# A selective scan and expert layer: x projected two units ahead, half of the B steps made on VectorE, softplus in place, all pieces placed anew

**Profile.** How to read it: one execution, slowest core, us unless ns; L and a number is a source line. 1 busy time by engine, 2 the same in 40 slices (tenths; PEclk the granted TensorE clock), 3 DMA queues, 4 the chain that set the end, 5 groups by cost and what they waited for, 6 DMA issues and landing times. The chain is left out here.

```text
span 2378.0 us, 68478 instructions
## 1 busy us (share of the span) xinstructions
PE 2111.4 (89%) x26114; PEld 1270.0 (53%) x26114; DVE 1768.7 (74%) x2992; ACT 1835.2 (77%) x4074; POOL 1772.8 (75%) x1716
## 2 busy tenths in 40 slices
PE   6888989898989898989898989898989878899997
PEld 2454545454555554545455555555545544688864
DVE  2687878787878788787878787878786878555556
ACT  5787888888888879797979797978787875455537
POOL 2688787878686969696969787878787877476654
PEclk8899999999999999999999999999999999899999
DMA  2132333333333323333223232323222333796667
GB/s 92 55 95 89 103 90 95 98 93 93 96 94 93 99 89 96 93 91 92 91 83 99 75 113 79 104 89 100 92 91 93 89 108 98 229 278 213 197 195 265
DMA packets 159218, 269.19 MB, mean 113 GB/s; under 512 B 26536, under 2 KB 74284, under 8 KB 158510
## 3 DMA queue, kind: packets, MB, share of 16 engines
q1 hardware_dynamic: 143294, 220.01, 30.6%
q0 software_dynamic: 15600, 44.79, 5.4%
HBM read 206.27 MB, written 58.45 MB: 111 GB/s over the span
## 5 line engine op out<-in xcount | busy, mean ns | idle before, releaser
L574 POOL TENSOR_TENSOR hc<-h,c_rep 128x512 f32<-128x512 f32 x1024 | 1284.8, 1276 | 369.6 <-DVE h L1129 122.6
L1129 DVE TENSOR_TENSOR_SCAN h<-g_ps,carry,h 128x512 f32<-128x512 f32 x1024 | 1281.5, 1274 | 104.2 <-ACT h L646 79.8
L646 ACT ACTIVATE h<-dt,a_mat 128x512 f32<-128x512 f32 x1024 | 692.0, 712 | 17.4 <-POOL hc L574 16.4
L924 PEld LDWEIGHTS g_ps<-b_steps,x_conv_rows 64*64 64x64 f32 x16384 | 491.5, 137 | 331.4 <-issue 237.5
L924 PE MATMUL g_ps<-b_steps,x_conv_rows 64*64 64x128 f32 x16384 | 569.4, 278 | 74.2 <-DVE h L1129 67.8
L885 PE MATMUL y_ps<-hc,dg_inv 64*64 64x512 f32 x2048 | 525.3, 628 | 23.1 <-POOL hc L574 22.5
L886 PE MATMUL y_ps<-hc,dg_inv 64*64 64x512 f32 x2048 | 523.9, 628 | 0.0
L885 PEld LDWEIGHTS y_ps<-hc,dg_inv 64*64 64x64 f32 x2048 | 141.5, 139 | 261.3 <-issue 168.1
L662 ACT ACTIVATE b_steps<-steps_of,bc_tok 128x64 f32<-128x64 f32 x1024 | 255.9, 341 | 0.0
L1628 POOL DMA_INDIRECT y_planes<-gathered,home x144 | 138.5, 962 | 97.3 <-DVE gathered L2032 74.4
L1120 DVE TENSOR_TENSOR g_ps<-g_ps,minus_u 128x16 f32<-128x16 f32 x512 | 86.8, 170 | 129.8 <-PE g_ps L924 127.2
(11 more groups left out here) (277 smaller groups left out, 2893.1 us busy)
## 6 DMA issues: line engine op xcount, KB each, us to landing
c_rep<-bc_rows SPq DMA_DIRECT2D x512, 256.0 KB
gathered<-slot_rows SPq DMA_DIRECT2D x144, 129.5 KB
gathered<-y_planes SPq DMA_DIRECT2D x32, 512.0 KB, 7.7
x_t<-in_x_t SPq DMA_DIRECT2D x16, 512.0 KB, 3.6
x_tok<-in_x_tok SPq DMA_DIRECT2D x16, 512.0 KB, 4.1
out<-x_t SPq DMA_DIRECT2D x16, 512.0 KB, 2.9
x_t_rows<-y_gated SPq DMA_DIRECT2D x15, 512.0 KB, 3.0
x_t<-x_t_rows POOLq DMA_DIRECT2D x15, 512.0 KB, 5.2
```

What stands on the lines that cost most here:

```text
L574: nc.gpsimd.tensor_tensor(hc[:, at_all % HCS], h[:, at_all % SLOTS], c_rep[:, at % CS], ALU.mult).then_inc(hc_ready, 1)
L646: nc.scalar.activation(h[:, (ITEMS * u + m) % SLOTS], dt[:, c], ACT.Exp, scale=a_mat[:, c, s:s + 1]).then_inc(factor_ready, 1)
L924: one = nc.tensor.matmul(g_ps[some, e, r * T + k * P:r * T + (k + 1) * P], x_rows[rows, c, k, some], steps_of, start=True, stop=True)
L1129: nc.vector.tensor_tensor_scan(slot, du, slot, carry[:, batch(u), c, s:s + 1], ALU.add, ALU.mult).then_inc(scanned, 1)
```

**Starting point.**

- time, median of 3 runs: 2379.16 us (2376.68 to 2380.75)
- the profiled execution's own time: 2379.85 us
- its span: 2378.0 us
- granted TensorE clock, mean: 0.963
- TensorE busy: 2111.4 us (89%)
- VectorE busy: 1768.7 us (74%)
- ScalarE busy: 1835.2 us (77%)
- GpSimd busy: 1772.8 us (75%)
- DMA, mean: 113 GB/s

**Task.**

```python
xz = x @ in_proj_w.T + in_proj_b
x_in, z = jnp.split(xz, 2, axis=-1)
x_conv = silu(sum(x_pad[:, k:k + L, :] * conv_w[..., k] for k in range(4)) + conv_b)
x_dbl = x_conv @ x_proj_w.T                  # dt_low, Bm, Cm
dt = softplus(dt_low @ dt_proj_w.T + dt_proj_b)
def step(h, inp):                            # A < 0, one step a token
    xt, dtt, Bt, Ct = inp
    A_bar = exp(dtt[..., None] * A)
    B_bar = (A_bar - 1.0) / safe_A * Bt[:, None, :]
    h = A_bar * h + B_bar * xt[..., None]
    y = einsum('bds,bs->bd', h, Ct) + D * xt
    return (h, y)
y = ys * silu(z)
x1 = layernorm(x + y @ out_proj_w.T + out_proj_b)
out = layernorm(x1 + shared_mlp(x1) + weighted_top2_experts(x1))
```

**Modification.** The projection of x for unit u + 2 (pieces `X0` to `X3`) is done in the second half of unit u; before, unit u + 1's was done in the first half of unit u. Unit 0's is still done at the start. The raw token rows are loaded into a buffer of their own, `x_raw`, and added to the output projection into `x_tok`; before, they were loaded into `x_tok`. The softplus polynomial is worked out in `x_arg`, and `poly` is gone. `BY_SCALAR` lists the blocks of B steps that ScalarE makes with 8 small activations each; the others are made by VectorE with one operation each. All tables of places are changed.

```diff
--- before.py
+++ after.py
@@ -65,7 +65,7 @@
 HCS = 8
 CS = 6
 
-BY_SCALAR = (0, 1, 2, 3, 4, 5, 6, 7)
+BY_SCALAR = (2, 4, 6, 7)
 HALVES = (slice(0, HALF_ROWS), slice(HALF_ROWS, P))
 
 
@@ -200,11 +200,11 @@
 
         x_t = sb("x_t", [P, 2, KT, T])
         x_tok = kept.x_tok
+        x_raw = sb("x_raw", [P, TT, DM])
         x_in = kept.room[:, TAPS_ROOM:PARTS_ROOM].rearrange("p (c t) -> p c t", c=CH)
         x_conv = sb("x_conv", [P, 2, CH, T])
         dt = sb("dt", [P, CH, T])
         gate = sb("gate", [P, CH, T])
-        poly = sb("poly", [P, 2, T])
         square = sb("square", [P, 2, T])
         x_arg = sb("x_arg", [P, 2, T])
         low = sb("low", [RANK + 2 * NS, T])
@@ -304,49 +304,51 @@
 
 
 
-        PARTS = {"x": 2, "z": 2, "o": 4, "c": TAPS, "low": 4, "lg": TT}
-        NEXT = ["x0", "x1", "x2", "x3", "c0", "c1", "c2", "c3", "low", "bc", "e", "d0", "d1", "a0", "a1", "b0", "b1", "T0", "T1"]
+        PARTS = {"x": 2, "X": 2, "z": 2, "o": 4, "c": TAPS, "low": 4, "lg": TT}
+        FIRST = ["x0", "x1", "x2", "x3"]
+        AFTER_NEXT = ["X0", "X1", "X2", "X3"]
+        NEXT = ["c0", "c1", "c2", "c3", "low", "bc", "e", "d0", "d1", "a0", "a1", "b0", "b1", "T0", "T1"]
         OWN = ["d2", "d3", "a2", "a3", "b2", "b3", "T2", "T3", "r0", "r1", "r2", "r3", "z0", "z1", "z2", "z3"]
         FIRST_OF = ("c0", "c2", "d0", "d2", "r0", "r2")
         ROUTING = ["o0", "o1", "t0", "t1", "lg", "pf"]
-        PLACE = [("x0", 1), ("x1", 1), ("d2", 4), ("d3", 4), ("T2", 5), ("T3", 8), ("a2", 11), ("c0", 11), ("c1", 11), ("a3", 15),
-                 ("b2", 15), ("b3", 15), ("o0", 15), ("o1", 17), ("x2", 19), ("z1", 20), ("z2", 21), ("z0", 21), ("r0", 24), ("r1", 24),
-                 ("z3", 24), ("x3", 25), ("c2", 27), ("c3", 27), ("low", 35), ("t1", 38), ("t0", 39), ("r2", 42), ("r3", 42),
-                 ("d0", 43), ("d1", 43), ("lg", 46), ("bc", 46), ("e", 50), ("T0", 50), ("a1", 54), ("pf", 55), ("a0", 57), ("b0", 58),
-                 ("T1", 58), ("b1", 59)]
+        PLACE = [("x0", 1), ("d2", 1), ("d3", 1), ("x1", 2), ("T2", 4), ("x2", 4), ("c0", 6), ("c1", 6), ("a3", 11), ("T3", 13),
+                 ("a2", 14), ("b3", 14), ("b2", 14), ("o0", 15), ("o1", 17), ("z3", 19), ("z0", 20), ("z1", 20), ("r0", 22), ("r1", 22),
+                 ("z2", 24), ("x3", 24), ("c2", 27), ("c3", 27), ("low", 35), ("t0", 37), ("r2", 41), ("r3", 41), ("t1", 43),
+                 ("d0", 44), ("d1", 44), ("bc", 47), ("lg", 47), ("X2", 50), ("X0", 52), ("e", 53), ("pf", 55), ("X3", 56), ("a0", 57),
+                 ("T0", 58), ("a1", 58), ("b0", 59), ("b1", 59), ("X1", 59), ("T1", 60)]
         A_AT = [m + -3 for m in range(ITEMS)]
         FILL_AT = [2 * f + (-2, -3)[f % 2] for f in range(FILLS)]
         JOIN_AT = [2 * f + 0 for f in range(FILLS)]
         SUM_AT = [4 * (n // 2) + (7, 7)[n % 2] for n in range(2 * QUADS)]
-        STEPS_AT = [58, 59, 62, 63, 66, 80, 80, 90]
-        SCATTER_AT = (1, 2, 4, 5, 7, 8, 10, 11)
-        ADD_RELU_AT = (58, 60, 14, 18)
-        Z_AT = (50, 5)
-        SUMS_AT = (19, 20)
-        SILU_AT = 33
-        SQUARES_AT = (53, 9)
-        ENDS_AT, BOTH_AT = 55, 57
-        MAX_AT, INDEX_AT, IDS_AT, CHOOSE_AT, CANDIDATES_AT, REDUCE_AT, PLACES_AT, NOTED_AT = 51, 52, 51, 55, 56, 61, 60, 63
-        ROOT_AT, INVERSE_AT, NORMALISE_AT = 23, 26, 31
-        X_T_AT, HALO_IN_AT, HALO_OUT_AT = 37, 8, 31
-        SKIP_AT = (25, 26, 44, 43)
+        STEPS_AT = [52, 52, 59, 59, 63, 71, 78, 78]
+        SCATTER_AT = (1, 5, 6, 7, 12, 13, 14, 15)
+        ADD_RELU_AT = (60, 61, 22, 29)
+        Z_AT = (53, 9)
+        SUMS_AT = (20, 21)
+        SILU_AT = 34
+        SQUARES_AT = (54, 10)
+        ENDS_AT, BOTH_AT = 57, 48
+        MAX_AT, INDEX_AT, IDS_AT, CHOOSE_AT, CANDIDATES_AT, REDUCE_AT, PLACES_AT, NOTED_AT = 52, 53, 54, 55, 57, 61, 61, 63
+        ROOT_AT, INVERSE_AT, NORMALISE_AT = 24, 24, 25
+        X_T_AT, HALO_IN_AT, HALO_OUT_AT = 32, 5, 40
+        SKIP_AT = (25, 28, 43, 42)
         SKIP_ADD_AT = (33, 44)
-        GATED_AT = (35, 38, 6, 7)
-        TOKENS_AT, ROWS_OUT_AT, BC_OUT_AT, PARTS_AT = 24, 45, 49, 55
-        C_AT = [4 * (n // 2) + n % 2 + 2 for n in range(2 * QUADS)]
-        CARRY_AT = [4 * q + 4 for q in range(QUADS)]
-        LATER_BY = {'T0': 3, 'T1': 1, 'T3': 2, 'a0': 1, 'a1': 1, 'a3': 1, 'b0': 1, 'b1': 2, 'b2': 1, 'b3': 2, 'bc': 2, 'c2': 2, 'c3': 2, 'd0': 1, 'd1': 1, 'low': 2, 'o0': 4, 'o1': 3, 'pf': 2, 'r0': 2, 'r1': 2, 'r2': 4, 't0': 1, 't1': 2, 'x3': 1, 'z0': 1, 'z2': 1, 'z3': 3}
+        GATED_AT = (38, 37, 4, 5)
+        TOKENS_AT, ROWS_OUT_AT, BC_OUT_AT, PARTS_AT = 27, 42, 32, 40
+        C_AT = [4 * (n // 2) + n % 2 + -14 for n in range(2 * QUADS)]
+        CARRY_AT = [4 * q + 5 for q in range(QUADS)]
+        LATER_BY = {'T1': 1, 'X2': 2, 'a0': 1, 'a1': 1, 'a3': 2, 'b1': 1, 'b2': 1, 'bc': 3, 'c1': 1, 'c2': 1, 'c3': 3, 'd0': 1, 'd1': 2, 'd2': 2, 'd3': 2, 'lg': 1, 'o0': 2, 'r0': 3, 'r1': 4, 'r2': 2, 'r3': 1, 't0': 1, 't1': 2, 'x0': 1, 'x3': 2, 'z0': 2, 'z1': 2, 'z3': 3}
         WHERE = dict(PLACE)
         ORDER = {t: n for n, (t, _) in enumerate(PLACE)}
         INNER = len(PLACE)
-        assert INNER == len(NEXT) + len(OWN) + len(ROUTING)
+        assert INNER == len(FIRST) + len(AFTER_NEXT) + len(NEXT) + len(OWN) + len(ROUTING)
 
         def parts_of(t):
             return PARTS.get(t, PARTS.get(t[0], 1))
 
         def held(u):
 
-            return [t for t, _ in PLACE if (t in NEXT and u < UNITS - 1) or (t in OWN and u >= 0) or (t in ROUTING and u > 0)]
+            return [t for t, _ in PLACE if (t in FIRST and u < 0) or (t in AFTER_NEXT and u < UNITS - 2) or (t in NEXT and u < UNITS - 1) or (t in OWN and u >= 0) or (t in ROUTING and u > 0)]
 
         FIRST_TILE = {}
         TILES_OF = {}
@@ -386,6 +388,13 @@
                 most[bank_of(u, t)] = t
             for bank, t in most.items():
                 eng.wait_ge(emptied[bank], tiles_before(u, t) + 1)
+
+        def x_taken(eng, n, some):
+
+            if n > 0:
+                emptied_all(eng, n - 2, [f"X{c}" for c in some])
+            else:
+                emptied_all(eng, -1, [f"x{c}" for c in some])
 
         def host(kind, c, u):
 
...
@@ -467,10 +475,10 @@
                         sp.dma_start(x_t[:, u % 2], d["x_t"][u + 2]).then_inc(x_t_in[u % 2], 16)
                     for cu, n in due(C_AT, m, u):
                         load_c(cu, n)
-                    if m == TOKENS_AT and u > 0:
-
-                        sp.wait_ge(scattered, 16 * 2 * TT * u)
-                        sp.dma_start(x_tok[:], d["x_tok"][u - 1]).then_inc(x_tok_in, 16)
+                    if m == TOKENS_AT and 0 <= u < UNITS - 1:
+                        if u > 0:
+                            emptied_all(sp, u, ["o0", "o1"])
+                        sp.dma_start(x_raw[:], d["x_tok"][u]).then_inc(x_tok_in, 16)
                     if m == ROWS_OUT_AT and u > 0:
                         emptied_all(sp, u, [max("t0", "t1", key=ORDER.get)])
                         sp.dma_start(d["x1_t"][u - 1], x1_t).then_inc(x1_t_out, 16)
...
@@ -600,7 +608,7 @@
             def add_relu(n, c):
 
                 emptied_all(pool, host("b", c, n), [f"b{c}"])
-                nc.gpsimd.tensor_tensor(dt[:, c], dt[:, c], poly[:, c % 2], ALU.add).then_inc(dt_ready, 1)
+                nc.gpsimd.tensor_tensor(dt[:, c], dt[:, c], x_arg[:, c % 2], ALU.add).then_inc(dt_ready, 1)
 
             for u in range(-1, UNITS):
                 for m in range(ITEMS):
@@ -626,7 +634,7 @@
                             add_relu(u, c)
                         elif c < 2 and u < UNITS - 1:
                             add_relu(u + 1, c)
-                    if u > 0 and m in SCATTER_AT:
+                    if u > 1 and m in SCATTER_AT:
                         scatter(u, SCATTER_AT.index(m))
 
         @block.scalar
@@ -702,7 +710,9 @@
                                          ACT.Copy).then_inc(emptied[bank], 1)
                     return
                 c = int(t[1:])
-                if kind == "x":
+                if kind in "xX":
+                    if kind == "X":
+                        act.wait_ge(halo_moved, count(u + 1, 2, 2))
                     nc.scalar.activation(x_in[:, c, HALO:], work[:, bank], ACT.Identity,
                                          bias=b_in[:, c:c + 1]).then_inc(emptied[bank], 1)
                 elif kind == "c":
@@ -726,10 +736,7 @@
                     own = u if c >= 2 else n
                     wait(act, factor_ready, count(own - 1, ITEMS, ITEMS // 2 if c < 2 else ITEMS))
 
-                    if c >= 2:
-                        emptied_all(act, u - 1, ["a0", "a1"])
-                    elif u >= 0:
-                        emptied_all(act, u, ["a2", "a3"])
+                    wait(act, dt_ready, count(own, CH, c // 2 * 2))
                     nc.scalar.activation(x_arg[:, c % 2], work[:, bank], ACT.Abs, bias=b_dt[:, c:c + 1]).then_inc(abs_done, 1)
```

(41 more changed lines are left out.)

**Effect.** Change in run time: -5.2%.

The changed kernel takes 2257.89 us (2250.45 to 2259.07, 4 runs) against 2379.62 us before (2376.68 to 2380.75, 4 runs): a ratio of 0.948, interval 0.946 to 0.950. The profiled execution has a span of 2257.3 us.

What follows compares the result with a forecast made beforehand. It took no engine as full mid-kernel, with scans setting the pace and time lying in waits between engines; -2.5 - 1.2 - 1.5 + 2.7 = -2.5 us a unit, over 15 units -38 us, gave 2341 us, range 2296 to 2392.

Steps and rivals of the forecast that it cites:

- time lies in waits between engines: Mid-kernel, no engine is full; VectorE, which runs the pace-setting scans, is idle 26 us a unit, decided by piece order.
- ScalarE's relief: Four of eight blocks of B steps leave ScalarE; half of VectorE's 5.0 us a unit wait for factors saved, 2.5 us.
- four x pieces out of the first half: In a unit's first half, fills no longer share TensorE with them; a fifth of VectorE's 7.7 us wait saved, 1.5.
- the rival: Last quarter: X pieces wait for two work banks ScalarE must empty; unit grows 1.5 us, 2402 us; slower chance 0.25.
- The raw rows' own buffer: At the token load: it lets the load start before the scatter is over, a wait that shows small; no term.
- The four operations on VectorE: Added in each unit, 128x512 each, at the skip product's 0.68 us: 2.7 us a unit more.
- The C rows: Loads stand earlier in the DMA queue's program; of GpSimd's 2.5 us a unit wait, 1.2 counted saved, given its slack.

**Why it was three times the forecast.**

**The main cause.** The kernel fell from 2379.6 to 2257.9 us because TensorE stands idle less: in one unit from the middle of each kernel (123.0 and 115.3 us long) its idle time fell from 12.6 to 5.6 us. Two moves did this together. TensorE's projection of x left a stretch in which TensorE was full for one in which it had room; and ScalarE, which has to empty the banks of these pieces there, gave half of the B steps (an operand of TensorE's fills) to VectorE. Neither pays much without the other: x moved alone gave 12 us (2367.5 us), the B steps moved alone cost 91 us (2471.1 us), and the changed kernel without the B steps' move took 2334.0 us, 76 us more than with it.

Before, in the scans of items 16 to 27, TensorE was busy 31.5 of 33.0 us and VectorE only 22.3: the scans waited for TensorE. In items 52 to 63 TensorE was busy 15.6 of 20.0 us. The change took 6.2 us of TensorE's work out of the first stretch, which became 6.3 us shorter, and put x into the last, which became 4.3 us longer.

Most kernels tie this stretch to TensorE's load. With x ahead alone, TensorE was busy 28.5 us and the stretch took 30.0; in the changed kernel with seven pieces of items 6 to 15 put back, 28.4 and 30.1 us. Like the stretch before and after, that is 1.05 to 1.06 times TensorE's busy time. With the B steps changed alone it is 1.00 times in the new order and 1.08 in the old. One kernel does not fit: when the first pair of convolution pieces left the stretch, with x already ahead, TensorE was busy 2.0 us less there and the stretch was only 0.2 us shorter, as TensorE then waited 1.9 us more for VectorE. Less load is thus not enough; what TensorE waits for must come earlier too.

The granted clock is not the cause. It was 0.963 in the mean before and 0.969 after, and 1.00 in items 16 to 27 of both.

**What the parts are worth.** In us a unit, by stretch; the first row is x ahead alone against the kernel before, the next three are what the changed kernel has over itself without the part, and negative is shorter:

| part | items 0-15 | 16-27 | 28-51 | 52-63 | unit |
|---|---|---|---|---|---|
| x two units ahead | -1.4 | -3.0 | -1.2 | +4.8 | -0.9 |
| half of the B steps on VectorE | -2.5 | +1.5 | +0.3 | -4.2 | -4.9 |
| the DMA queue's order | -1.1 | +1.1 | -1.2 | +0.1 | -1.2 |
| seven pieces of items 6 to 15 | +0.5 | -3.4 | +0.1 | +0.9 | -1.9 |
| the whole change | -3.6 | -6.2 | -2.4 | +4.1 | -8.1 |

In the kernel's time these four are 12, 76, 26.5 and 26.5 us (2367.5, 2334.0, 2284.4 and 2284.4 us), 141 against the 122 us of the whole. That they come near is no proof that they are independent: half of the B steps on VectorE cost 91 us in the old order (2471.1 us) and 43 us with their blocks placed better (2422.7 us), but saved 45 us once x and the first convolution pair had moved (2477.0 to 2432.0 us), and 76 us in the changed kernel. In the old order the last quarter was nearly as full for VectorE (18.7 of 20.0 us) as for ScalarE (19.8), so there was little room on VectorE to take work from ScalarE. In the changed kernel TensorE is busy 23.6 of 24.3 us there and VectorE 21.3.

**Right: time lies in waits between engines, and the change shortens them.** VectorE's idle time fell from 25.7 to 15.0 us a unit, while its busy time rose by 2.7 us. The forecast took the 1620 us that it read for 13 units; they are 13.2, so that its 26 us were 25.7, which changes little.

**Wrong, and the step that failed: ScalarE's relief, "I take half of that as saved, 2.5 us".** The forecast priced the four blocks that leave ScalarE by one wait alone, VectorE's for the factors of the scans, and set 2.7 us of added work on VectorE against it: together 0.2 us a unit lost. In the changed kernel the exchange is worth 119.8 - 114.9 = 4.9 us a unit gained, net of VectorE's work, the largest term of all. The path that the sum left out goes through the banks. With all B steps back on ScalarE, TensorE waited 42.3 us in 13 units for ScalarE to empty the bank of an x piece, a wait that the changed kernel does not have, and VectorE's wait for TensorE's fills was 10.1 us a unit instead of 4.4. The wait that the forecast did price, for the factors, was 6.3 instead of 3.4 us, about the size that it gave. Nor is the term one of its own: in the old order it was worth less than nothing.

**Mis-sized, too high: four x pieces out of the first half, "I count a fifth, 1.5" us of VectorE's wait for fills.** With the B steps left on ScalarE and the other parts undone, it gave 0.9 us a unit. The wait for fills did fall about as priced, from 7.5 to 5.6 us a unit, and items 0 to 51 became 5.7 us shorter. But the last quarter became 4.8 us longer, for which the sum had no term and only the rival had one. VectorE's wait for ScalarE's part of the softplus polynomial grew from 0.5 to 2.6 us a unit. The waits for TensorE's output projection (6.1 us a unit before) and for the matmul before the skip product (3.4), which the forecast did not count, shrank to 0.4 us and to nothing only with the whole change.

**Left at nothing: the new places of the other pieces.** The forecast said that the order of the pieces decides the waits, and gave no term for it. Seven pieces of items 6 to 15 put back where they stood before cost 1.9 us a unit, 26.5 us in all. The raw rows' own buffer was put at nothing too; VectorE now waits 2.9 us a unit for the DMA that scatters the old token rows, before it may write new ones.

**The four operations on VectorE, 2.7 us, were mis-sized.** They take 4 x 0.96 = 3.8 us. In the changed kernel about half of them take 0.7 to 0.8 us, the others 1.0 us and more, and the longest 3.0 us.

**The C rows, 1.2 us a unit, came out in size, in part by luck.** These rows are what GpSimd multiplies the scans' output with. Undoing the DMA queue's whole order, not only theirs, cost 1.2 us a unit in the middle, and more in the first and last units, 26.5 us in all. But GpSimd then waited 6.1 us a unit for them, not the 2.5 us of which the forecast took half.

**The rival was real and was outweighed.** The forecast named a crowded last quarter as the way to a slower kernel. It came: the last quarter grew by 4.1 us in the mean, more than the 2.8 us of that rival. With x ahead alone it ate nearly all of the gain.

**Still open.** The raw rows' own buffer and the polynomial in place were not tried by themselves. VectorE waits 2.9 us a unit for the scatter now, where it had waited for TensorE; whether an earlier scatter would gain was not tried. Why the units at both ends gained more than those in the middle was not looked into.

**What to carry to other kernels.**

Cut a repeated unit into stretches and compare each engine's busy time in each; a mean of 89% can hide a stretch at 95% beside one at 78%. Before you move work from the one to the other, see which engine is full where it will land: here 4.8 of 5.7 us a unit were given back until a second move relieved that engine. Price the relief of an engine by all that waits for it, the banks that it empties included, and not by the one wait that carries its name. And undo parts from both ends, since a part can cost 91 us alone and be worth 76 us with the rest.

**What the runs showed of the hardware.**

A VectorE product of two operands in SBUF (128x512) took 0.67 us at its shortest and 4.89 us when it began while GpSimd ran four operations without a pause; it ended 0.55 us after the last of them. With the four blocks moved a few items none took over 1.8 us. The Trainium skill, page "SBUF — State Buffer", section "SBUF: two separate sides", says that a VectorE operation with two SBUF inputs and a GpSimd operation that reads SBUF lock each other out for a whole instruction. The trace agrees, and shows more: the wait outlasted one instruction and went on to the end of GpSimd's run.

TensorE's granted clock was 1.00 up to 807 us in one unit of the kernel before, and 0.62 over the next 4.5 us, behind a wait of 2.2 us. In the kernel with x ahead and the first convolution pair early it was 0.50, which is 1.2 of 2.4 GHz, for 9.6 us, behind a wait of 2.9 us and through one of 4.1 us; the same 64x512 matmul took 1.06 instead of 0.59 us in it. The two stretches of before:

```profile
803.00:807.00 4.00, 2.07 (x44) 1.38 (x36) 1.62 (x2) 3.97 (x7) 3.82 (x4) 1.00 0.21 74
807.00:811.50 4.50, 4.23 (x48) 2.28 (x52) 4.01 (x6) 4.50 (x9) 4.03 (x6) 0.62 0.45 150
```

These waits of TensorE cost more than their length, but the runs give no simple rule. In the kernel with the convolution pair early, a wait of 2.5 us that ended at 867.1 us left the clock at 1.00; in the changed kernel it fell to 0.51 for some 7 us with no pause of TensorE, behind 3 us of the routing's small matmuls (128x16 and less). The two stretches, in this order:

```profile
865.00:872.00 7.00, 4.86 (x51) 3.84 (x52) 5.22 (x7) 5.42 (x20) 4.84 (x4) 1.00 0.00 1
...
825.00:832.00 7.00, 7.00 (x50) 3.21 (x46) 5.03 (x13) 4.73 (x8) 4.49 (x5) 0.51 0.37 109
```
